# Loading each tile of x as 120 rows and 8 rows in a mixture-of-experts bias kernel

### What is the reference?

```python
att = softmax(gelu(gelu(cond @ W0 + b0) @ W1 + b1) @ W2 + b2)        # 128 x 8
agg_w = einsum('bk,koi->boi', att, weight)
flat = (einsum('boi,bih->boh', agg_w, x) + (att @ bias_k)[:, :, None]).reshape(8192, 1024)
scores = softmax(flat @ router.T + router_bias)                      # 8192 x 64
topk_w, topk_idx = top_k(scores, 8)
out = x + flat * topk_w.sum(-1) + w_dense @ expert_bias              # w_dense: topk_w at topk_idx
```

### Which lines change?

Every tile of x is loaded by two transfers, one of rows 0 to 119 and one of rows 120 to 127. Each adds 16 to the same semaphore, so the waits for a tile count 32 in place of 16. The stores stay as they are.

```diff
+LOAD_ROWS = [slice(0, P - 8), slice(P - 8, P)]
+LANDED = 16 * len(LOAD_ROWS)
...
             def load_x(j):
-                sp.dma_start(x_sb[:, j % SLOTS, :], x_tiles[j]).then_inc(x_loaded[j % SLOTS], 16)
+                for rows in LOAD_ROWS:
+                    sp.dma_start(x_sb[rows, j % SLOTS, :], x_tiles[j][rows, :]).then_inc(x_loaded[j % SLOTS], 16)
...
                     for k in (j, j + 1):
-                        dve.wait_ge(x_loaded[k % SLOTS], 16 * (k // SLOTS + 1))
+                        dve.wait_ge(x_loaded[k % SLOTS], LANDED * (k // SLOTS + 1))
...
             def turn_first(j):
-                pe.wait_ge(x_loaded[j], 16)
+                pe.wait_ge(x_loaded[j], LANDED)
```

### What does the profiler show before the change?

One profiled execution on the slowest core, in us unless ns is written; L12 is line 12 of the kernel. 1 busy time (PEld: TensorE's weight loads), 2 busy tenths in 40 slices (PEclk: granted clock), 3 DMA queues, 4 the chain that ended last, 5 costly groups with the idle time before them and its releaser, 6 DMA issues.

```text
span 231.6 us, 8045 instructions
## 1 busy us (share of the span) xinstructions
PE 219.3 (95%) x3514; PEld 122.5 (53%) x3514; DVE 147.5 (64%) x440; ACT 119.9 (52%) x132; POOL 34.3 (15%) x33
## 2 busy tenths in 40 slices
PE   3999999998999999999899999999999989999991
PEld 2897775453765545545544644554554725434330
DVE  2432889995699897589619892689639830770002
ACT  3537675345426523753357433734373427767662
POOL 2502203002402300140002400240012202000000
PEclk9999999999999999999999999999999999999997
DMA  6999999995970998699779999899974404485877
GB/s 166 378 413 323 345 406 404 413 360 204 366 245 3 358 367 319 237 364 376 299 267 328 368 383 334 294 353 369 349 294 184 178 8 183 185 339 207 345 287 277
DMA packets 19811, 68.76 MB, mean 297 GB/s; under 512 B 2430, under 2 KB 2944, under 8 KB 19776
## 3 DMA queue, kind: packets, MB, share of 16 engines
q1 hardware_dynamic: 19480, 68.17, 79.1%
q10 hardware_dynamic: 296, 0.07, 0.1%
HBM read 34.68 MB, written 33.55 MB: 295 GB/s over the span
## 4 chain that ended last, share of the span: by engine, by line
PE 84%; DVE 8%; ACT 2%; issue 2%; DMA 1%; ACTq 1%; DVEq 0%
PE out_ps L666 36%; PE p_ps L560 19%; PE p_ps L666 5%; PE p_ps L606 4%; DVE xT_sb L414 4%; PE p_ps L614 3%; PE p_ps L577 3%; PE p_ps L571 2%; PE p_ps L588 2%; PE out_ps L668 2%; DMA scores<-in_L_cond_b_dram 1%; PE out_ps L672 1%; ACT out_sb L304 1%; PE p_ps L594 1%; DVE out_sb L541 1%
## 5 line engine op out<-in xcount | busy, mean ns | idle before, releaser
L672 PE MATMUL out_ps<-x_sb,aT_own 64*64 64x512 f32 x228 | 106.2, 595 | 0.7 <-issue 0.7
L666 PE MATMUL out_ps<-x_sb,aT_own 64*64 64x512 f32 x228 | 105.9, 594 | 0.7 <-ACT out_sb L304 0.6
L304 ACT ACTIVATE out_sb<-out_ps,out_bias,w_sum 128x1024 f32<-128x1024 f32 (+1 forms) x57 | 65.8, 1194 | 47.4 <-PE out_ps L672 47.3
L668 PE MATMUL out_ps<-experts_sb,sT_sb 64*64 64x512 f32 x192 | 89.4, 598 | 0.0
L670 PE MATMUL out_ps<-experts_sb,sT_sb 64*64 64x512 f32 x192 | 89.4, 598 | 0.0
L414 DVE STREAM_TRANSPOSE xT_sb<-x_sb 128x1024 f32<-128x1024 f32 x56 | 64.8, 1214 | 23.5 <-DMA x_sb<-in_x_dram 23.5
L666 PEld LDWEIGHTS out_ps<-x_sb,aT_own 64*64 64x64 f32 x228 | 27.6, 133 | 54.8 <-issue 41.3
L560 PE MATMUL p_ps<-xT_sb,rT 32*64 32x256 f32 x1792 | 52.7, 377 | 1.8 <-issue 1.3
L560 PEld LDWEIGHTS p_ps<-xT_sb,rT 32*64 32x64 f32 x1792 | 40.2, 131 | 18.4 <-issue 12.6
L672 PEld LDWEIGHTS out_ps<-x_sb,aT_own 64*64 64x64 f32 x228 | 27.7, 132 | 2.1 <-issue 2.1
L251 POOL TENSOR_TENSOR z_halves<-z_halves 128x512 f32<-128x512 f32 x7 | 8.9, 1275 | 109.3 <-ACT z_halves L285 109.3
(11 more groups left out here) (111 smaller groups left out, 285.1 us busy)
## 6 DMA issues: line engine op xcount, KB each, us to landing
x_sb<-in_x_dram SPq DMA_DIRECT2D x64, 512.0 KB, 6.8
out_dram<-out_sb SPq DMA_DIRECT2D x62, 512.0 KB, 3.8
out_dram<-out_sb SPq DMA_DIRECT2D x4, 256.0 KB, 2.8
experts_sb<-n_L_ffn_expert_bias_dram SPq DMA_DIRECT2D x2, 256.0 KB, 13.6
out_sb<-L_ffn_router_weight_dram SPq DMA_DIRECT2D x1, 256.0 KB, 3.8
out_sb<-in_L_cond_weight_dram SPq DMA_DIRECT2D x4, 32.0 KB
out_sb<-in_cond_dram SPq DMA_DIRECT2D x1, 64.0 KB, 2.0
out_sb<-in_L_cond_W_dram SPq DMA_DIRECT2D x1, 64.0 KB
```

The costliest lines, as they stand in the source:

```text
L304: nc.scalar.activation(out_sb[:, j % OT, cols], out_bank(j)[:, cols], ACT.Identity, bias=out_bias[:, j % KEEP:j % KEEP + 1], scale=w_sum[: ...
L666: nc.tensor.matmul(into[low, to_a], aT_own[low, own, :], x_sb[low, s, to_a], start=first, stop=last)
L668: nc.tensor.matmul(into[low, to_b], sT[high, own_high, low], experts_sb[high, to_b], start=first, stop=last)
L672: done = nc.tensor.matmul(into[high, to_b], aT_own[high, own, :], x_sb[high, s, to_b], start=first, stop=last)
```

### How fast was the old version?

| what | value |
|---|---|
| median of 3 runs | 231.53 us (231.52 to 232.81) |
| the profiled execution's own time | 233.49 us |
| span of the profile | 231.6 us |
| TensorE matmul busy | 219.3 us (95%) |
| VectorE busy | 147.5 us (64%) |
| ScalarE busy | 119.9 us (52%) |
| chain that ended last | TensorE 84%, VectorE 8%, DMA 1% |
| DMA queue of SyncE and its kind | 19480 packets, 68.17 MB, 79.1% |
| loads of x | 64 of 512 KB, issue 0.48 us (median), 6.8 us from issue to landing (median) |
| VectorE's waits for x at L414 | 23.5 us in 7 waits |

### What was predicted before the run?

TensorE was taken to bound the kernel; some tenths of a microsecond lost in the last groups, perhaps as much in the head, nothing elsewhere: 231.53 plus 0.7 gives 232.2 us, likely between 231.2 and 235.5.

### What happened to the run time?

Slower: a run takes 10.2% more time than it did.

The kernel takes 257.53 us in place of 231.53 us (medians of 6 runs each): slower, with a ratio of 1.1018 and a 95% interval of 1.0933 to 1.1103. The profiled execution took 259.43 us, its span is 257.6 us, 26.0 us more than before.

The account below looks back on a forecast made before the run.

Parts of the forecast that it names:

- TensorE bounds the kernel: From 103 to 180 us TensorE is busy 76.28 of 77 us; from 6 to 35 us none of its waits ends on x.
- A ninth row on some engines: On some DMA engines the 8-row piece adds a ninth row: loads an eighth longer, share 0.88 to about 0.935.
- A pair of tiles lands 0.4 to 1.0 us later: Loads of x arrive later by that much; VectorE's last transposes feel it, costing some tenths of a microsecond in the last groups.
- a gap of nearly 2 us: In the head, a half ready near 36.5 us is taken by TensorE at 38.31; an eighth more uses most of this.
- The strongest rival: Loop's DMA share passes 1.0, last five groups each overrun 1 us or more: 237 us; slower by over 1% given 0.28.
- 64 more issues on SyncE: Extra x load issues on SyncE, by the median 0.48 us each, add about 1.0 us behind every pair of tiles.

### Why was the prediction wrong?

The prediction was 232.2 us, between 231.2 and 235.5, with some tenths of a microsecond lost. The main cause of the miss: cut into 120 and 8 rows, a tile of x goes into SBUF at little more than half the rate of one transfer of 128 rows. While loads alone are under way, from 6 to 35 us, the DMA engines are full in both kernels (share 1.03 before, 0.97 after), but moved 373 GB/s before and 218 after, and the kernel went from 231.53 to 257.53 us. With 64 and 64 rows, each on 16 engines by the count of completions, the rate was 234 GB/s and the time 256.21 us; with 112 and 16 rows, on 16 engines as well, 272 GB/s and 248.53 us (242.10 to 253.35); with two transfers that each span all 128 rows, split by columns, 330 GB/s and 232.08 us. So it is neither the second transfer nor, in the main, the number of engines. Reading the halves from even and odd rows of HBM left the rate at 236 GB/s, so for the halves the narrower stretch of HBM isn't it either. What is left is which rows of SBUF one transfer spans. That the 120 rows are slow by themselves, the loop shows: with the split in tiles 26 to 63 alone and their last 8 rows left out, the kernel took 237.63 us against 232.13, though it loaded a sixteenth less there.

Point by point:

- *TensorE bounds the kernel, and no wait of it in the head ends on a load of x.* True of the kernel before, and not enough: the head's DMA was full, so its loads were on time only because of the rate. With it at 218 GB/s TensorE waited 2.0 us for the first tiles, VectorE's transposes waited 3.33, 5.47 and 3.40 us for x one after the other, and TensorE's first half of the router's matmuls came at 53.64 in place of 38.31 us.
- *A ninth row on some engines makes loads there an eighth longer, and the DMA share of the loop goes from 0.88 to 0.935.* This step failed. It priced the engines by rows, at the time of a row before, and the time of a row is what changed: a packet took 224 ns in the mean, completions included, where it had taken 151 (busy time of 16 engines from 6 to 35 us over the packets in it). The uneven share is real (7 more completions a tile, as 15 and 8 engines would give), but the splits into 64 and 64 rows and into 112 and 16, with 16 engines in both pieces, are slow as well.
- *A pair of tiles lands 0.4 to 1.0 us later, and the last groups lose some tenths of a microsecond.* The place was right, the size was not. With the split in tiles 26 to 63 alone the kernel took 236.81 us against 231.27, 5.5 us more. The last transposes of a group waited up to 6.05 us for x, and TensorE waited for the logit addition in four groups, 5.0 us in all, where before it was one wait of 0.5.
- *In the head there is a gap of nearly 2 us, of which an eighth more time on the engines uses most.* Mis-sized most of all: 15.3 us were lost by the first half of the router's matmuls, and 18.5 by the first logit addition of 8 tiles. TensorE was busy for only 17.23 of the 25 us from 35 to 60, and its granted clock was 0.86 of full in the mean of that stretch (0.50, the 1.2 GHz level, from 54 to 56 us, behind 5.16 us without work).
- *The strongest rival: the two pieces use the engines worse than by one row in eight, the DMA share of the loop passes 1.0, and the last five groups lose 1 us or more each, for 237 us.* This came nearest, in the loop: 236.81 us with the split there alone, though the share from 110 to 180 us was 0.96 and did not pass 1.0. It left the head out, which costs three times as much. That the two times are so close is partly luck: its 237 us was meant for the split of all tiles, which took 257.53.
- *64 more issues on SyncE, about 1.0 us behind every pair of tiles.* Harmless as such: the split by columns issues the same number and took 232.08 us against 231.27. SyncE's issues of x do stand on the chain that ended last after the change, with 11%, and the longest took 2.70 us, before 1.50. That they wait there for a queue that drains slowly is not shown; by columns the longest took 2.24 us and nothing was lost.

What stays open: the share of the 8-row piece, which was not left out in the head, and which the traces do not settle in the loop; and how much of the 5.8 us lost between the second and the third logit addition of 8 tiles is the loop's own. With the split in tiles 26 to 63 alone that step lost 3.3 us (from 77.69 to 103.59 us, before from 78.14 to 100.79).

### What carries over to other kernels?

Keep a load from HBM on all 128 rows of SBUF; when it has to be cut, cut it by columns: two pieces for every tile cost 0.3% by columns and 5 to 10% by rows here. Before a change to transfers is priced by rows or bytes, ask whether the rate itself stays. The DMA share was 0.97 at 218 GB/s and 1.03 at 373, so a full share is read together with the GB/s beside it. And look at the stretch where the DMA engines are full with loads alone: a slower rate there turned into delay at once, and 18.5 of the 26.0 us were lost by the first logit addition of 8 tiles.

### What did the runs show of the hardware that was not expected?

The split into 112 and 16 rows ran at 272 GB/s, faster than the split into 64 and 64 at 234, so an equal cut was not the better one. That each of the 16 engines takes an equal share of a piece's rows is not shown. And the split costs less in the loop, where stores run beside the loads: from 110 to 205 us the kernel after moved 315 GB/s at a share of 0.93, against 321 at 0.88 from 103 to 180 us before. In a head of loads alone the change cost 15 us; with the split in the loop alone it cost about 1 us a group. That it is the stores that hide the rest is not shown.
